# Self-attention with values in pieces, a four-column reciprocal and six key slots; a merged norm and a shorter router stage

### Which function is being tuned?

```python
def _mha(x, y, ...):                       # layer 1, first: y is x, 16 heads of 32
    q = einsum('bsc,hcd->bhsd', _ln(x), wq)
    k = einsum('btc,hcd->bhtd', _ln(y), wk)
    v = einsum('btc,hcd->bhtd', _ln(y), wv)
    a = softmax(einsum('bhsd,bhtd->bhst', q, k) * D ** -0.5)
    if causal:                             # it is here: the mask keeps t > s, after the softmax
        mask = (arange(t)[None, :] > arange(s)[:, None])
        a = a * mask
    o = einsum('bhst,bhtd->bhsd', a, v)
    x_out = x + o @ li1_w + li1_b
    ...
x = x + _L1_xattn_ref(_layernorm(x))       # which begins with x = _ln(xx, ln1_g, ln1_b)
...
logits = xt @ w_g                          # router of layer 1: top 2 of 8 experts
gates = softmax(xt @ wg)                   # router of layer 3: top 1 of 8
```

### What was edited?

- `self_attention`: the value products of a quad are issued in three pieces, one behind each of the next quad's second to fourth unit. The turned weights and the output in PSUM therefore have two homes, and the normalisation comes one quad later.
- The reciprocal is taken of four columns; GpSimd spreads it to 128.
- Six slots for keys, an earlier split for the next heads, and another order of its loads. The room comes from the input rows, which are stored to DRAM and fetched back during the output projection.
- `layer1_attention`: two row norms one after the other become one stage; the second norm's scale is worked out from the first's variance (`norm_again`).
- `route`: TensorE transposes the rows directly, one group ahead, without VectorE's copies; two buffers for the turned rows; the loops are unrolled.

```diff
-def self_attention(nc, k, QT, KT, V, scratch):
+def self_attention(nc, k, QT, KT, V, room, more_room):
-    KR = 5
-    ARENA = 39
+    KR = 6
+    CHUNKS = 3
+    def turned_weights_of(n):
+        q = row_block(n)
+        at = head(n) * (QB - q)
+        return pT[q % 2][:, at:at + QB - q, :]
...
@@ sync: the next heads' keys and queries @@
-                    sp.wait_ge(s_ready, after(before + NU // 2))
-                    stack_queries(it, 0)
                     for h in range(HG):
                         m = it * HG + h
+                        if h == KR - HG:
+                            sp.wait_ge(s_ready, after(last + NU // 2))
+                            stack_queries(it, 0)
...
@@ gpsimd, behind each mask @@
+                    if head(n) == HG - 1:
+                        Q = quad(n)
+                        pool.wait_ge(inverse_done, after(Q + 1))
+                        pool.wait_ge(inverse_turned, after(Q))
+                        pool.tensor_copy(wide.rearrange("p (h w) -> p h w", w=SH),
+                                         inv[:, Q % 2, :].unsqueeze(2).to_broadcast([P, HG, SH])).then_inc(inverse_spread, 1)
...
@@ tensor @@
-                def values(Q):
+                def values(Q, part):
...
-                    for c in range(q, QB):
+                    size = -(-(QB - q) // CHUNKS)
+                    for c in range(q + part * size, min(q + (part + 1) * size, QB)):
                         for h in range(HG):
...
-                    if n and head(n) == 0:
-                        turn_inverse(quad(n) - 1)
-                        values(quad(n) - 1)
+                    if n >= HG:
+                        if head(n) == 0:
+                            turn_inverse(quad(n) - 1)
+                        else:
+                            values(quad(n) - 1, head(n) - 1)
...
@@ scalar and vector: copies of the turned weights @@
-                    if head(n) == 1:
-                        dve.wait_ge(o_ready, after(quad(n)))
+                    if head(n) == 0 and quad(n) > 1:
+                        dve.wait_ge(o_ready, after(quad(n) - 1))
...
@@ vector @@
-                    dve.wait_ge(inverse_turned, after(Q))
-                    dve.reciprocal(inv.rearrange("p (h w) -> p h w", w=SH), rs[:, Q % 2, :].unsqueeze(2).to_broadcast([P, HG, SH])
-                                   ).then_inc(inverse_done, 1)
+                    dve.wait_ge(inverse_spread, after(Q - 1))
+                    dve.reciprocal(inv[:, Q % 2, :], rs[:, Q % 2, :]).then_inc(inverse_done, 1)
...
-                    if n + NU < ALL and n % NU == 6 * HG - 4:
+                    if n + NU < ALL and n % NU == 10:
                         split_high(n // NU + 1)
-                    if n + NU < ALL and n % NU == 6 * HG - 2:
+                    if n + NU < ALL and n % NU == 12:
                         split_low(n // NU + 1)
...
-                    if n >= HG and head(n) == 1:
-                        normal(quad(n) - 1)
+                    if n >= 2 * HG and head(n) == 0:
+                        normal(quad(n) - 2)
...
@@ out_project_turned, sync @@
+                sp.dma_start(*meanwhile).then_inc(moved, 16)
+                sp.wait_ge(moved, after(16))
@@ layer1_attention @@
-        layer_norm_rows(nc, k, k.x, y, None)
-        layer_norm_rows(nc, k, y, y, ("L1_xattn_ln1_g", "L1_xattn_ln1_b"), a)
+        layer_norm_rows(nc, k, k.x, y, ("L1_xattn_ln1_g", "L1_xattn_ln1_b"), a, keep=kept, twice=True)
@@ new @@
+def norm_again(dve, step, norm):
+    rstd, var, dif, nw = (norm[:, 7 + j, :] for j in range(4))
+    step(dve.tensor_tensor(dif, rstd, rstd, ALU.mult))
+    step(dve.scalar_tensor_tensor(out=var, in0=var, scalar=-EPS, in1=dif, op0=ALU.add, op1=ALU.mult))
+    step(dve.tensor_scalar(var, var, EPS, None, ALU.add))
+    step(dve.tensor_scalar(nw.bitcast(I32), var.bitcast(I32), 1, None, ALU.logical_shift_right))
+    step(dve.tensor_scalar(dif.bitcast(I32), nw.bitcast(I32), -1.0, float(ROOT_SEED), ALU.mult, ALU.add))
+    for _ in range(NEWTON):
+        step(dve.scalar_tensor_tensor(out=nw, in0=dif, scalar=-0.5, in1=var, op0=ALU.mult, op1=ALU.mult))
+        step(dve.tensor_tensor(nw, nw, dif, ALU.mult))
+        step(dve.scalar_tensor_tensor(out=dif, in0=nw, scalar=1.5, in1=dif, op0=ALU.add, op1=ALU.mult))
+    step(dve.tensor_tensor(rstd, rstd, dif, ALU.mult))
@@ route @@
-                with dve.Fori(0, G) as g:
-                    normalise_group(dve, g, xn, rows, None, turned, normed)
...
-                with pe.Fori(0, G) as g:
-                    turn_group(pe, g, k, xn, psT, normed, turned, copied, 1)
-                    pe.wait_ge(copied, after((g + 1) * 2))
+                turn(0)
+                pe.wait_ge(w_loaded, after(16))
+                for g in range(G):
+                    pe.wait_ge(copied, after((g + 1) * 2))
+                    if g + 1 < G:
+                        turn(g + 1)
```

More of the change, by code:

```diff
@@ L244, in turn_group, with copy_group @@
         m.then_inc(turned, 1)
-def copy_group(act, g, xT, psT, gains, turned, copied, xT_read, reads):
+def copy_group(act, g, xT, psT, gains, turned, copied, xT_read, reads, ring=1):
     for q in range(2):
         if q == 0 and xT_read is not None:
-            act.wait_ge(xT_read, after(g * reads))
+            act.wait_ge(xT_read, after((g - ring + 1) * reads))
         act.wait_ge(turned, after(g * GT + (2 * q + 2)))
@@ L1163, in self_attention @@
     key_head = lambda n: n // NU * HG + n % HG
[L1165 to L1169, removed]
+    def turned_weights_of(n):
+        q = row_block(n)
+        at = head(n) * (QB - q)
+        return pT[q % 2][:, at:at + QB - q, :]
     with ExitStack() as held:
         sb = tiles(nc, held)
-        parts = (sb("q_high", [P, SEQ]), scratch[:, 3 * SEQ:4 * SEQ])
+        parts = (sb("q_high", [P, SEQ]), more_room[:, 3 * SEQ:4 * SEQ])
         kst = sb("kst", [P, KR, SEQ])
         qst = sb("qst", [P, 2, HG, SEQ // 2])
-        pr = scratch[:, 0:3 * SEQ].rearrange("p (r n) -> p r n", r=3)
-        pT = sb("pT", [P, ARENA, P])
+        pr = more_room[:, 0:3 * SEQ].rearrange("p (r n) -> p r n", r=3)
+        pT = (room.rearrange("p (c n) -> p c n", n=P), sb("pT", [P, HG * (QB - 1), P]))
         neg = sb("neg", [P, 2])
         rs = sb("rs", [P, 2, HG])
-        inv, invT = KT[:, 0:P], KT[:, P:2 * P]
+        inv = sb("inv", [P, 2, HG])
+        wide, wideT = KT[:, 0:P], (KT[:, P:2 * P], KT[:, 2 * P:3 * P])
         with stage(nc, "split_done", *(f"keys_stacked_{s}" for s in range(KR)), "queries_stacked_0", "queries_stacked_1",
                    "s_ready", "max_done", "exp_done", "masked", "near_turned", "near_copied", "far_turned", "far_copied",
-                   "o_ready", "inverse_done", "inverse_turned", "inverse_copied", "o_done") as (
+                   "o_ready", "inverse_done", "inverse_spread", "inverse_turned", "inverse_copied", "o_done") as (
                 block, split_done, *rest):
@@ L1187, in self_attention @@
             (s_ready, max_done, exp_done, masked, near_turned, near_copied, far_turned, far_copied,
-             o_ready, inverse_done, inverse_turned, inverse_copied, o_done) = rest[KR + 2:]
+             o_ready, inverse_done, inverse_spread, inverse_turned, inverse_copied, o_done) = rest[KR + 2:]
             key_loads = lambda m: 16 * 4 * (m // KR + 1)
@@ L1214, in _ @@
                 for it in range(1, NB):
-                    before = (it - 1) * NU
+                    last = (it - 1) * NU
                     sp.wait_ge(split_done, after(4 * it + 4))
-                    sp.wait_ge(s_ready, after(before + NU // 2))
-                    stack_queries(it, 0)
                     for h in range(HG):
                         m = it * HG + h
+                        if h == KR - HG:
+                            sp.wait_ge(s_ready, after(last + NU // 2))
+                            stack_queries(it, 0)
                         if m >= KR:
@@ L1225, in _ @@
                         stack_keys(m)
-                    sp.wait_ge(s_ready, after(before + NU))
+                    sp.wait_ge(s_ready, after(last + NU))
                     stack_queries(it, 1)
@@ L1270, in turn_inverse @@
                 def turn_inverse(Q):
-                    pe.wait_ge(inverse_done, after(Q + 1))
-                    pe.wait_ge(inverse_copied, after(Q))
-                    pe.transpose(k.ps[:, 7, 0:P], inv, k.ident[:, :]).then_inc(inverse_turned, 1)
-                def values(Q):
+                    pe.wait_ge(inverse_spread, after(Q + 1))
+                    pe.wait_ge(o_done, after(Q - 1))
+                    pe.transpose(k.ps[:, 6 + Q % 2, P:2 * P], wide, k.ident[:, :]).then_inc(inverse_turned, 1)
+                def values(Q, part):
                     n, q, it = Q * HG, Q % QB, Q // QB
-                    pe.wait_ge(near_copied, after(n + HG))
-                    pe.wait_ge(far_copied, after(wide_before(n + HG)))
-                    pe.wait_ge(o_done, after(Q))
```

(103 more changed lines are left out.)

### What does the profiler show before the change?

How to read it: one execution, slowest core, us unless ns; L and a number is a source line. 1 busy time by engine, 2 the same in 40 slices (tenths; PEclk the granted TensorE clock), 3 DMA queues, 4 the chain that set the end, 5 groups by cost and what they waited for, 6 DMA issues and landing times. The chain is left out here.

```text
span 3638.9 us, 50198 instructions
## 1 busy us (share of the span) xinstructions
PE 2706.2 (74%) x16078; PEld 2107.0 (58%) x16078; DVE 2190.9 (60%) x4300; ACT 1265.3 (35%) x2611; POOL 705.2 (19%) x905
## 2 busy tenths in 40 slices
PE   6984867877878589762889387889698799776363
PEld 4842345554557367652788265469674488555363
DVE  4657268887866666641766365954456744653364
ACT  1410267777743123311323032544223453211231
POOL 1011012222211012105222311311202211100443
PEclk7987979888988789865999688999899899895677
DMA  1011032223200000013221101000000000100332
GB/s 31 5 56 34 4 79 58 47 51 80 57 33 0 9 6 8 25 58 129 78 81 53 56 4 58 1 12 0 31 1 18 1 1 6 49 4 26 132 104 76
DMA packets 76943, 142.01 MB, mean 39 GB/s; under 512 B 13937, under 2 KB 46697, under 8 KB 75625
## 3 DMA queue, kind: packets, MB, share of 16 engines
q1 hardware_dynamic: 72169, 127.32, 11.6%
q0 software_dynamic: 4608, 12.59, 1.1%
HBM read 81.08 MB, written 25.17 MB: 29 GB/s over the span
## 5 line engine op out<-in xcount | busy, mean ns | idle before, releaser
L1352 DVE TENSOR_REDUCE neg<-ps 128x1 f32<-128x1024 f32 x256 | 308.8, 1206 | 129.6 <-PE ps L1249 127.5
L299 PE MATMUL ps<-w2h,hh 128*128 128x256 f32 x896 | 274.3, 306 | 89.5 <-DVE hl L293 62.7
L299 PE MATMUL ps<-xh,w1h 128*128 128x512 f32 (+2 forms) x704 | 259.5, 369 | 81.9 <-ACT hw L2616 25.5
L1304 ACT ACTIVATE base_rows<-ps,neg 128x1024 f32<-128x1024 f32 x256 | 284.9, 1113 | 69.2 <-DVE neg L1352 66.0
L1249 PE MATMUL ps<-kst,qst 128*128 128x512 f32 x512 | 211.4, 498 | 74.6 <-DMA kst<-KT 52.5
L300 PE MATMUL ps<-w2l,hh 128*128 128x256 f32 x896 | 264.4, 295 | 0.0
L301 PE MATMUL ps<-w2h,hl 128*128 128x256 f32 x896 | 263.9, 295 | 0.0
L300 PE MATMUL ps<-xl,w1h 128*128 128x512 f32 (+2 forms) x704 | 252.9, 359 | 0.0
L301 PE MATMUL ps<-xh,w1l 128*128 128x512 f32 (+2 forms) x704 | 251.3, 357 | 0.0
L299 PEld LDWEIGHTS ps<-w2h,hh 128*128 128x128 f32 x896 | 183.8, 205 | 103.9 <-issue 96.3
L1235 POOL TENSOR_TENSOR base_rows<-base_rows,upper 128x128 f32<-128x128 f32 x256 | 124.0, 484 | 616.0 <-ACT base_rows L1304 616.0
(11 more groups left out here) (340 smaller groups left out, 6356.1 us busy)
## 6 DMA issues: line engine op xcount, KB each, us to landing
qst<-q_high SPq DMA_DIRECT2D x128, 64.0 KB, 2.0
qst<-QT SPq DMA_DIRECT2D x128, 64.0 KB, 2.0
kst<-base_rows SPq DMA_DIRECT2D x64, 128.0 KB, 2.4
kst<-KT SPq DMA_DIRECT2D x64, 128.0 KB, 2.4
w1s<-in_L_ffn_c_fc SPq DMA_DIRECT2D x8, 1024.0 KB, 5.6
w2s<-in_L_ffn_c_proj SPq DMA_DIRECT2D x8, 1024.0 KB, 8.3
w1s<-in_L_ffn_w SPq DMA_DIRECT2D x8, 1024.0 KB, 7.3
w2s<-in_L_ffn_w SPq DMA_DIRECT2D x8, 1024.0 KB, 9.8
```

The costliest lines, as they stand in the source:

```text
L299: pe.matmul(out, lh, rh, start=start, stop=False)
L1304: act.activation(pr[:, n % 3, :], k.ps[:, 2 * (n % 2):2 * (n % 2) + 2, :].rearrange("p a n -> p (a n)"), ACT.Exp, bias=neg[:, n % 2:n % 2 ...
L1352: dve.tensor_reduce(neg[:, n % 2:n % 2 + 1], k.ps[:, 2 * (n % 2):2 * (n % 2) + 2, :], AX.XY, ALU.max, negate=True).then_inc(max_done, 1)
```

### How long did it take before?

| | |
|---|---|
| time, median of 3 runs | 3638.92 us (3632.89 to 3643.81) |
| profiled execution | 3640.7 us, span 3638.9 us |
| mean granted clock of TensorE | 0.846 |
| busy TensorE, VectorE | 2706.2 us (74%), 2190.9 us (60%) |
| busy ScalarE, GpSimd | 1265.3 us (35%), 705.2 us (19%) |
| self-attention: first split to last normalisation | 446.57 to about 1045 us |

### Faster or slower?

Change in run time: -2.4%.

The changed kernel takes 3549.61 us (median of 4 runs, 3545.5 to 3553.2) against 3639.16 us: ratio 0.9755, 95% interval 0.9736 to 0.9773. The forecast was 3564 us, 3522 to 3606, faster.

| stage | before | after | difference |
|---|---|---|---|
| row norms ahead of the attention | 38.5 | 26.9 | -11.6 |
| self-attention, first split to last normalisation | 598.4 | 531.8 | -66.6 |
| output projection, with the reload beside it | 38.1 | 39.6 | +1.5 |
| the two router stages | 27.8 + 27.9 | 22.3 + 22.3 | -11.1 |
| all else, unchanged code | 2908.2 | 2900.8 | -7.4 |

A forecast was written before the change was run, and what follows sets the result against it. VectorE was taken as nearly full in layer 1's self-attention. Its terms of 89 us were counted as 55; with 12 for the norms and 8 for the routers that made 75 us saved, 3564 us, range 3522 to 3606.

The forecast's parts named there:

- the loads, "perhaps 10 us": Layer 1's self-attention: six key slots and an earlier split let two heads of the next block load ahead, perhaps 10 us.
- The reciprocal, 0.74 us a quad, 47 us: Self-attention, VectorE: a reciprocal of four columns costs some 0.2 us instead of 0.94, saving 0.74 us a quad, 47 us.
- the loop of maximum, exponential and scores: Self-attention: this loop over two score buffers stands close behind VectorE, so not all of the 89 us reaches the end.
- The values in three pieces, 0.5 us a quad, 32 us: Self-attention: value products in pieces spread VectorE's wait for scores over three units, saving 0.5 us a quad, 32 us.
- The sum of the attention, 55 us,: Self-attention: of 89 us from reciprocal, values and loads, 55 are counted, as other work stands close behind.
- The three terms: Self-attention: reciprocal 47 us, values in pieces 32 us and earlier loads perhaps 10 us, together 89 us.
- The norm stage, 12 us,: Row norms: one stage of 14.7 us goes, 14 short steps at 0.2 us come back, 12 us saved.
- The routers, 4 us each,: Two router stages: the copy ahead of TensorE and the wait for ScalarE between groups go, about 4 us each.
- The store and reload beside longer work: Input rows: their store and reload lie beside longer work; no time is counted for them.
- The strongest way to slower: Self-attention: GpSimd's spread at 0.48 us on each quad's path adds 31 us against 20 saved: 3650 us; slower 0.05.

### Why was the prediction right, and which term of it was wrong?

**The main cause.** The change made the kernel faster by 90 us (3639 to 3550), and 66.6 us of the 95.2 us between the two profiled executions lie in the self-attention. The largest part there is the earlier start of the loads of the next heads' queries and keys. They can start when VectorE has split these into high and low parts, and the change moves that split from units 20 and 22 of each 32 to units 10 and 12. With the early split alone the old kernel took 3611.0 us, where runs of the old kernel beside it took 3641.5; with the same split and the loads held back it took 3642.0 us, beside 3640.4; the changed kernel with the split put back took 3588.4 us instead of 3549.6. Undone one by one in the changed kernel, measured from the first to the last reciprocal of the stage, the early split is worth 36.6 us, the narrow reciprocal with GpSimd's spread 17.3, the values in pieces 14.7 and the sixth slot 0.5. Together that is 69.1 us; all at once they gave 64.4, so the parts nearly add up. Not undone alone were the new order of the loads and the later normalisation with its two homes for the turned weights.

**How the loads did it.** Of the 64 quads (a quad is four heads and one block of 128 queries) each eight use the same four heads, so there are eight groups and seven changes of heads. The issue of DMAs on the old kernel's SyncE queue, in order of time, at the first of them, and the first score products that waited for the keys:

```profile
523.46 0.51 SPq L1207 DMA_DIRECT2D qst<-q_high  x1
524.01 0.59 SPq L1207 DMA_DIRECT2D qst<-QT  x1
...
532.88 0.59 SPq L1207 DMA_DIRECT2D qst<-QT  x1
533.51 1.22 SPq L1198 DMA_DIRECT2D kst<-base_rows  x2
...
542.39 1.22 SPq L1198 DMA_DIRECT2D kst<-KT  x2
```

```profile
540.70 1.22 PE L1249 MATMUL ps<-kst,qst 128*128 128x512 f32 x2 [1.43 <-DMA kst<-KT]
```

The split ends at 523.4 us. From one issue to the next it takes 0.63 us, so 16 copies of queries take 10 us before the first key is asked for, and the four heads of keys another 10. TensorE wanted those keys from 539.3 us on and waited 1.43 us, then 0.73 us; over seven changes of heads the waits beyond the first fill were 27.4 us (52.5 less 25.1). In the new kernel the first two heads' keys are issued from 490 us on and the queries by 506, and no wait beyond the first fill is left:

```profile
490.13 1.14 SPq L1198 DMA_DIRECT2D kst<-x_rows  x2
...
505.61 0.59 SPq L1207 DMA_DIRECT2D qst<-QT  x1
```

The Trainium skill, "DMA: Bandwidth & Descriptors", section "Issuing engines are not separate DMA queues", calls the time to initiate a DMA usually small beside the DMA itself; here it is 0.63 us beside 2.0 us from issue to landing, and since one queue issues all of them, it adds up to 20 us for the 32 copies. That the late start is what costs is shown by the run with the loads held back; the pace of the queue was not varied.

**The clock rose with it, not by the loads alone.** In the last four quads of the first seven groups of heads TensorE was granted 0.69 to 0.83 of its clock in the old kernel, a mix of its 1.2 and 2.4 GHz levels, and 1.00 in the new one, where a pair of score products took 0.73 us instead of up to 1.22. At the old kernel's second change of heads the fall followed a wait for keys:

```profile
606.88 0.73 PE L1249 MATMUL ps<-kst,qst 128*128 128x512 f32 x2
...
610.00 1.22 PE L1249 MATMUL ps<-kst,qst 128*128 128x512 f32 x2 [2.29 <-DMA kst<-KT]
```

The Trainium skill, "TensorE: Matmul & The Clock Gate", section "HAM oscillation — how this bites in real kernels", describes a loop that waits for a transfer in every pass and starts the next pass at the lower clock; these two rows agree. At the first change of heads, though, the clock had fallen by 527.7 us, ahead of the first wait for keys at 539.3 us and behind a wait for VectorE, which had the split to do:

```profile
523.78 0.30 PE L1260 MATMUL ps<-ident,base_rows 128*128 128x128 f32 x1 [2.31 <-DVE pT L1362]
...
524.05 0.71 PE L1249 MATMUL ps<-kst,qst 128*128 128x512 f32 x2
...
527.72 1.22 PE L1249 MATMUL ps<-kst,qst 128*128 128x512 f32 x2
```

And with the early split alone, where no wait for keys was left beyond the first fill, the old kernel's clock in these quads was still 0.84 to 1.00. How much of the 33 us is the wait and how much a slower clock was not separated; between the runs with the loads early and late the waits for keys alone grew by 36.9 us, as much as the 32.6 us of time.

**The step that was mis-sized: the loads, "perhaps 10 us".** The prediction named TensorE's 52.5 us of waits for keys and counted 10 of them, without setting the first fill apart or looking at where the rest fell. The first fill was 25.1 us; the other 27.4 us could be had, and they were on the path: with the early split alone they went, and 33.0 us of the stage's time with them. In the changed kernel the early split was worth 36.6 us, not 10.

**The reciprocal, 0.74 us a quad, 47 us.** The instruction was sized rightly (60.3 us of busy time became 10.8), its worth was not: with the reciprocal over 128 columns back on VectorE, and GpSimd's spread gone, the stage took 17.3 us more, 0.27 us a quad. The prediction took VectorE for nearly full; it was busy for 466.5 of the stage's 598.5 us, 78%. The prediction did say that not all would arrive, because the loop of maximum, exponential and scores and TensorE's work in the long first quads stand close behind. With the wide reciprocal the first interval of a group of heads (from one quad's reciprocal to the next) was 0.66 us longer, the next five 0.16 to 0.44 us, and the last two no longer at all. VectorE's busy share does not tell which: with the wide reciprocal it was busy for 7.48 of 8.80 us in the first interval of the second group and for 8.06 of 8.40 us in the last. TensorE's work did not hold the gain back where it was nearly full, at 8.00 of 8.20 us in that first interval of the changed kernel. Why the last two gave nothing was not tried; the loop that the prediction names would fit.

**The values in three pieces, 0.5 us a quad, 32 us.** Half of it: with the values in one block again the stage took 14.7 us more, 0.23 a quad.

**The sum of the attention, 55 us,** came out at 64 to 67. The three terms summed to 89 and were cut to 55 without a working; undone one by one they gave 69. Two terms too high, one far too low and a guessed cut nearly cancelled: that the total was near is in good part luck, and no proof of its parts.

**The norm stage, 12 us,** was 11.6: one stage of 14.7 us went, and 15 steps at 0.21 us came back (318.53 to 321.67 us), where the prediction counted 14 at 0.2. **The routers, 4 us each,** were 5.5 each: 27.8 us became 22.3. **The store and reload beside longer work** held for the store; the stage with the reload grew by 1.5 us, VectorE's wait for its bias row being 7.66 us instead of 5.26, and TensorE's granted clock 0.86 instead of 0.89. Whether the reload in the same queue is why was not tried.

**The strongest way to slower** was GpSimd's spread on the path of each quad, at the 0.48 us of a mask, with the other gains gone. It did not happen. A spread took 0.29 us. TensorE's waits for GpSimd grew from 2.0 to 13.8 us, but with the spread taken out and the wide reciprocal back the kernel took 3569.3 us instead of 3549.6, so the trade pays.

**Not explained:** 7.4 us in unchanged code, 5.9 of them in the stages that follow the output projection, where the granted clock rose from 0.86 to 0.88.

### What carries over to other kernels?

When transfers for the next block are issued late, look not only at the wait that names them but at the queue that issues them: here 32 copies from one queue, 0.63 us apart, took 20 us, and moving ahead what releases them was worth more than making VectorE's work cheaper. Set the first fill apart before pricing such a wait. Before pricing an instruction's saving on a busy engine, ask what the engine waits for in each of the stage's repeated parts; here 0.77 us saved in each quad gave 0.66 us in one part and nothing in two others, and the engine's busy share did not tell which. A run with one part alone, and a second one that keeps its place but takes away its effect, settle what a sum of guesses can't.

### What did the runs show of the hardware?

- A reciprocal over 128 columns took 942 ns, over 4 columns 168 ns: 6.2 ns a column, where the maximum over 1024 scores took 1.2 ns a column. The Trainium skill, "VectorE: DVE Perf Modes", section "First, the fixed hardware budget", says that the reciprocal is an iterative divide; five times the time a column fits that, though no row shows the steps.
- SyncE issued one 64 KB copy within SBUF every 0.63 us, and 128 KB copies at the same pace (two in 1.27 us).
- In the router stage TensorE was busy for 20.5 of 22.4 us and yet stayed at a granted clock of 0.50, 1.2 GHz, as in the idle stretch ahead of it; so the unbroken work there was worth only the waits that it removed.
